# Four normalising activations moved ahead of the gate activations on ScalarE

## The chip, the cores and the metric

The kernel runs on one core of a Trainium2 chip. The metric is the device time of one execution in microseconds (us). Every number here is of float32 work. The core has a matrix engine (TensorE, PE in the rows; PEld is its weight load), VectorE (DVE), ScalarE (ACT), GpSimd (POOL) and a queue that issues transfers (SyncE, SP). Each engine runs its own list of instructions in the order written and waits on semaphores.

## The reference

A macaron block on x of shape (8, 1024, 256): a gated recurrent feed-forward, an attention-like part with a gated delta rule over 16 heads, and the same feed-forward again, each on a normalised input and added to x.

```
x = x + 0.5 * ffn(layernorm(x))
x = x + attn(layernorm(x))
x = x + 0.5 * ffn(layernorm(x))

def ffn(x):                       # a recurrence over the first axis, c of width 256
    def step(c, xt):
        ft = sigmoid(xt @ wf.T + c @ uf.T + bf)
        it = sigmoid(xt @ wi.T + c @ ui.T + bi)
        gt = tanh(xt @ wc.T + c @ uc.T + bc)
        return ft * c + it * gt
    return tanh(x @ wo.T + c_final @ uo.T + bo)

def attn(x):
    static_out = x @ W.T
    k = rmsnorm(x per head) * k_norm_w;  q = k;  v = -static_out
    S = lam*S;  S += beta * k (outer) (v - k^T S);  o = q^T S     # along 1024 tokens
    return layernorm(static_out + o) * o_norm_w + o_norm_b
```

The first axis has length 8, so the feed-forward's recurrence has 8 steps for each token, and all tokens are independent. The delta rule's state S runs along the 1024 tokens.

## The kernel before

The tokens are cut into 8 blocks of 128. For each block the recurrence takes 8 steps (`TILE = 8`). The first feed-forward (`ff`) goes over blocks 0 to 7, then the second (`fg`) over blocks 0 to 7. One loop counts steps through both: `for i in range(JOIN, END)`, i from 48 to 130, is the second half of the program (`second_pe`, `second_act`, `second_dve`, `second_pool`, `second_sp`), and t = i mod 8 is the step within its block. `step_of(i)` names the feed-forward, block and step.

Into the second half the 64 hops of the delta rule's state are woven, one a step, from i = 49 to 112. A hop is a set of 32 small matmuls with the state `zbd` (`hop_states_pe`, L1058), a copy `e` by ScalarE (`hop_act`, L1084), another 32 matmuls (`hop_update_pe`, L1075), and the state written again in two parts, by ScalarE (`state_act`, L1092) and VectorE (`state_dve`, L1099). The work that prepares attention blocks ("pieces", ordered by the table `PERIOD`) fills the steps up to about i = 81.

One step of the recurrence in the second half is:

- TensorE: hop matmuls (L1058), the recurrent matmuls of the gates f and i (L445, weights `u`, input `cst`), hop update (L1075), the recurrent matmuls of gate g (L445), then in advance the input matmuls of the next step (L445 on `ffn_rows` or `kg_rows`) with the pieces between them. Before the first of these it waits for `fi_read`, as they write the bank that the sigmoids read (L439); before those of gate g it waits for `g_read` (L441). In a block's last step, t = 7, the output matmuls L512 stand in their place (`pe_h`): the first pair waits for `fi_read` (L504), the second for `g_read` (L507).
- ScalarE: copy `e`, 4 sigmoids (L462, their end raises `fi_read`), 4 state activations (L1092), 2 tanh (L469, their end raises `g_read`), then the rest.
- VectorE: `fc` (L484), its part of the state (L1099), `ig` (L488), the new `cst` (L490), then the rest.

After each group of 8 hops an attention block n is finished by `post_dve`, `post_act` and `post_pool`. `post_of(i)` gives the block n and the stage u of it: i = 57 + 8n + u. At u = 1 VectorE takes the row statistics of the attention output, at u = 2 (t = 3) it works out the coefficients of its layer norm (`coefficients_bn`: 8 aggregations L89, then a chain of 12 small operations L57 to L65 that ends with L95, whose end raises `found`). At u = 3 (t = 4) ScalarE applies the norm to 8 tiles (L107, `ln3.apply`) and GpSimd multiplies and adds each (L1165, L1167). At u = 5 (t = 6) VectorE takes the statistics (L83) and the coefficients (L89 to L95) of the norm in front of the second feed-forward, and at u = 6 (t = 7) ScalarE applies them to 8 tiles (`fg.ln.apply`, again L107); the transposes L405 read them. `LayerNorm.apply` waits for `found` once ahead of its tiles. `post_act(act, i, half)` does 4 of the 8 tiles a call; it is called twice in each step i, and does something at u = 3 and u = 6 alone, so at 16 places of the program. They are called Y0 to Y7 (u = 3 of block n) and X0 to X7 (u = 6 of block n) below. Hops run beside all of them but Y7 and X7, which come after the last hop.

Of the kernel before, what the change touches and what calls it, by code (L numbers as in the profile page):

```python
# [27 lines left out]
class Link:  # L28
# [13 lines left out]
    def wait_pos(self):  # L42
        wait_pos(self.eng, self.sem, self.at)
# [116 lines left out]
def hop_at(i):  # L160

    s = i - FIRST_HOP
    return s if 0 <= s < HOPS else None
# [92 lines left out]
def build(nc, x, weights, cols, rows, lanes, out):  # L256
    ctx = ExitStack()
    with ctx:
# [619 lines left out]
        def pieces(eng, b, names, prep, solve):  # L878

            for behind, name in names:  # L880
                if 0 <= b.n - behind < NB:
                    prep(eng, b.n - behind, name)
                    solve(eng, b.n - behind, name)
# [195 lines left out]
        def hop_act(act, s):  # L1079

            j, a = divmod(s, 2)
            act.wait_ge(ks_full, s + 1)
            wait_pos(act, aligned[a], 16 * Q * j)
            act.copy(es[a], E_BANK).then_inc(e_done, 1)  # L1084

        def state_act(act, s):
            if s == HOPS - 1:
                return
            act.wait_ge(kte_full, s + 1)
            for c in range(SETS):  # L1090
                rows, cols = slice(64 + 32 * (c // 2), 96 + 32 * (c // 2)), slice(HD * c, HD * c + HD)
                act.activation(zbd[rows, C:2 * C, cols], S_BANKS[rows, :, cols], ACT.Copy,  # L1092
                               scale=mask4[rows, c:c + 1]).then_inc(z_done, 1)
# [23 lines left out]
        def post_of(i):  # L1117

            n, u = divmod(i - FIRST_HOP - AT_POST, TILE)
            return (Block(n), u) if 0 <= n < NB else (None, None)  # L1120
# [22 lines left out]
        def post_act(act, i, half):  # L1143
            b, u = post_of(i)
            if b is None:
                return
            tiles = range(4 * half, 4 * half + 4)
            if u == 3:
                ln3.apply(act, b.n, xn, xn, tiles)
            elif u == 6:  # L1150
                fg.ln.apply(act, b.n, xn, xt[b.p], tiles)
# [18 lines left out]
        def step_of(i):  # L1170

            b, t = divmod(i, TILE)
            if b < NB:
                return ff, Block(b), t
            return (fg, Block(b - NB), t) if b < 2 * NB else (None, None, t)

        def ending(i):

            b, t = divmod(i, TILE)
            if t != 0 or i == JOIN or b > 2 * NB:  # L1180
                return None, None
            return (ff, Block(b - 1)) if b <= NB else (fg, Block(b - 1 - NB))

        def starting(i):

            f, b, t = step_of(i + 1)
            return (f, b) if f is not None and t == 0 else (None, None)

        def period_of(i, part):
            b, t = divmod(i, TILE)  # L1190
            return Block(b), PERIOD[t][part]
# [37 lines left out]
        def second_act(act):  # L1229
            for i in range(JOIN, END):  # L1230
                f, b, t = step_of(i)
                s = hop_at(i)
                old, done = ending(i)
                new, nxt = starting(i)
                if s is not None:
                    hop_act(act, s)
                if t == 0 and f is not None:
                    if i == SECOND:
                        act.wait_ge(ff.h_full, 4 * NB)
                    f.act_front(act, b, (2,))  # L1240
                if f is not None:
                    f.act_step(act, b, t, (0,))
                    if t == 0:
                        f.act_front(act, b, (3,))
                if s is not None:
                    state_act(act, s)
                if f is not None:
                    f.act_step(act, b, t, (1,))
                post_act(act, i, 0)
                if done is not None:  # L1250
                    for j in (2, 3) if old is ff else range(4):
                        old.act_h(act, done, j)
                for part in range(4):
                    pieces(act, *period_of(i, part), prep_act, solve_act)
                post_act(act, i, 1)
                if t == 7:
                    for part in (1, 3):
                        pieces(act, Block(i // TILE), CLOSE[part], prep_act, solve_act)
                if nxt is not None:
                    if i == SECOND - 1:  # L1260
                        act.wait_ge(ff.h_full, 4 * (NB - 1) + 2)
                    if new is fg and nxt.n == 1:
                        act.wait_ge(kg_out, 64 * NB)
                    new.act_front(act, nxt, (0, 1))
                if t == 7 and f is ff:
                    for j in (0, 1):
                        ff.act_h(act, b, j)
# [224 lines left out]
        with nc.Block() as block:  # L1492
            @block.sync
            def _(sp):
                first_sp(sp)
                second_sp(sp)

            @block.vector
            def _(dve):
                first_dve(dve)  # L1500
                second_dve(dve)

            @block.gpsimd
            def _(pool):
                first_pool(pool)
                second_pool(pool)

            @block.scalar
            def _(act):
                first_act(act)  # L1510
                second_act(act)

            @block.tensor
            def _(pe):
                first_pe(pe)
                second_pe(pe)
# [29 lines left out]
```

## Time and profile before

| | |
|---|---|
| median of 3 runs | 1401.43 us (1396.9 to 1405.32) |
| profiled execution, its own time | 1405.32 us |
| its span | 1403.5 us |
| mean granted clock of TensorE | 0.973 of full |
| busy share: PE, PEld, DVE, ACT, POOL | 92%, 84%, 62%, 47%, 19% |

The busy shares are means over the span. The second half of the program fills the span from about 605 us on. In the timeline each row has the start, the time taken, the engine, the line, output and inputs, and a count where equal instructions were merged; what stands in brackets is the idle time of that engine just ahead of the row and who ended it. A float32 matmul shows as two rows of the count, so x24 of L445 is 12 matmuls.

### The profile page before, as it was taken

To read this page: it belongs to the slowest core of one execution; us is meant where nothing else is said; L and a number is where in the kernel's file an instruction comes from. 1 tells how busy PE (TensorE), PEld (TensorE's weight loads), DVE (VectorE), ACT (ScalarE), POOL (GpSimd) and SP (SyncE) were. 2 spreads that over 40 slices of the span, in tenths; PEclk is the share of its full clock that TensorE was granted. 3 is DMA by queue.
4 is the path that set the end of the run, shared out by engine and by line. 5 is a ranking of instruction groups with operands and counts; after the bars stand their busy time and mean duration, and the time that the engine had idled before them with its cause. 6 is when DMAs were issued, how large, how long until landed. Compare 5 with 4: busy or idle time off the path is not lost.

```text
span 1403.5 us, 58092 instructions
## 1 busy us (share of the span) xinstructions
PE 1293.8 (92%) x25763; PEld 1180.3 (84%) x25763; DVE 871.6 (62%) x2147; ACT 666.3 (47%) x1623; POOL 269.6 (19%) x350
## 2 busy tenths in 40 slices
PE   4999999999999999988899888999899999999987
PEld 3989898988989988877878787888898989898886
DVE  2656796866868757659656874764454646464632
ACT  2234444353543535553554455455365665565432
POOL 0022211131111300203501250140130505040500
PEclk9999999999999999999989999999999999999999
DMA  4011111202112123233223221522423333243000
GB/s 143 1 53 39 47 34 70 72 33 77 62 65 79 56 77 90 72 98 117 64 63 125 69 79 54 164 81 66 145 90 113 96 110 99 92 120 107 5 31 30
DMA packets 72378, 108.36 MB, mean 77 GB/s; under 512 B 12352, under 2 KB 49472, under 8 KB 70080
## 3 DMA queue, kind: packets, MB, share of 16 engines
q1 hardware_dynamic: 72128, 104.65, 23.0%
q8 instruction: 203, 3.33, 1.0%
q14 instruction: 47, 0.39, 0.1%
HBM read 53.74 MB, written 50.86 MB: 75 GB/s over the span
## 4 chain that ended last, share of the span: by engine, by line
PE 70%; DVE 17%; ACT 6%; issue 4%; DVEq 0%; ACTq 0%
PE ps L445 38%; PE ps L512 7%; PE ps L868 6%; PE ps L1058 4%; PE ps L1075 3%; PE ps L675 3%; ACT gates L462 2%; PE ps L704 2%; DVE prod L790 2%; ACT zbd L1092 2%; DVE inv L793 2%; PE ps L405 2%; DVE ln_bn L83 2%; DVE hs L526 1%; PE ps L684 1%
## 5 line engine op out<-in xcount | busy, mean ns | idle before, releaser
L445 PE MATMUL ps<-cst,wt 128*128 128x128 f32 x2688 | 357.0, 286 | 7.0 <-DVE cst L490 6.4
L445 PEld LDWEIGHTS ps<-cst,wt 128*128 128x128 f32 x2688 | 324.0, 196 | 19.3 <-DVE cst L490 7.4
L445 PE MATMUL ps<-ffn_rows,wt 128*128 128x128 f32 x2304 | 302.9, 283 | 11.3 <-DVE hs L526 4.6
L445 PEld LDWEIGHTS ps<-ffn_rows,wt 128*128 128x128 f32 x2304 | 279.7, 196 | 21.9 <-issue 13.6
L462 ACT ACTIVATE gates<-ps,colv 128x128 f32<-128x128 f32 x448 | 127.7, 368 | 230.2 <-PE ps L445 229.9
L484 DVE TENSOR_TENSOR fc<-gates,cst 128x256 f32<-128x256 f32 x112 | 52.9, 472 | 243.0 <-ACT gates L462 243.0
L1161 POOL TENSOR_TENSOR ffn_rows<-ffn_rows,rowv 128x256 f32<-128x256 f32 x64 | 52.7, 858 | 356.2 <-DMA ffn_rows<-x_scratch 356.2
L868 PEld LDWEIGHTS ps<-inv_cols,kv 32*32 32x32 f32 x8192 | 84.9, 106 | 34.2 <-issue 15.2
L868 PE MATMUL ps<-inv_cols,kv 32*32 32x32 f32 x8192 | 100.4, 195 | 13.9 <-issue 9.1
L1092 ACT ACTIVATE zbd<-ps,mask 32x256 f32<-32x256 f32 x252 | 103.8, 457 | 11.2 <-PE ps L1075 8.2
L445 PE MATMUL ps<-kg_rows,wt 128*128 128x128 f32 x768 | 96.5, 279 | 6.5 <-DVE hs_more L526 3.5
L445 PEld LDWEIGHTS ps<-kg_rows,wt 128*128 128x128 f32 x768 | 89.6, 192 | 10.5 <-issue 5.8
L512 PE MATMUL ps<-wt,ffn_rows 128*128 128x256 f32 x384 | 93.6, 386 | 4.0 <-DVE hs L526 3.4
L83 DVE BATCH_NORM_STATS2 ln_bn<-ffn_rows 128x6 f32<-128x256 f32 x256 | 86.6, 412 | 14.0 <-ACT sc L1465 13.5
L101 POOL TENSOR_SCALAR key_rows<-ffn_rows,ln_stats 128x256 f32<-128x256 f32 x64 | 39.3, 627 | 281.5 <-PE ps L839 265.0
L488 DVE TENSOR_TENSOR ig<-gates 128x256 f32<-128x256 f32 x128 | 61.6, 481 | 46.7 <-ACT gates L469 43.2
L1058 PE MATMUL ps<-zbd,xsb 128*32 128x64 f32 x4096 | 84.4, 237 | 3.4 <-issue 3.3
L1058 PEld LDWEIGHTS ps<-zbd,xsb 128*32 128x32 f32 x4096 | 74.3, 149 | 14.9 <-issue 9.7
L650 POOL TENSOR_TENSOR kg_rows<-key_rows,g_tok 128x512 f32<-128x512 f32 x32 | 46.9, 1496 | 188.4 <-DVE key_rows L604 188.4
L512 PEld LDWEIGHTS ps<-wt,ffn_rows 128*128 128x128 f32 x384 | 69.5, 190 | 16.2 <-DVE hs L526 4.5
L1084 ACT COPY e<-ps 128x512 f32<-128x512 f32 x64 | 37.4, 584 | 95.8 <-PE ps L1058 95.8
L1099 DVE TENSOR_TENSOR zbd<-ps,mask 64x1024 f32<-64x1024 f32 x63 | 76.2, 1210 | 7.9 <-PE ps L1075 7.9
(123 smaller groups left out, 1793.7 us busy)
## 6 DMA issues: line engine op xcount, KB each, us to landing
xs_scratch<-xs_out SPq DMA_DIRECT2D x32, 512.0 KB, 3.6
xsb<-xs_scratch SPq DMA_DIRECT2D x256, 64.0 KB
ffn_rows<-x SPq DMA_DIRECT2D x32, 256.0 KB, 3.5
x_scratch<-ffn_rows SPq DMA_DIRECT2D x32, 256.0 KB, 2.7
kg_scratch<-kg_rows SPq DMA_DIRECT2D x32, 256.0 KB, 2.8
kgb<-kg_scratch SPq DMA_DIRECT2D x256, 32.0 KB, 2.2
e_scratch<-e SPq DMA_DIRECT2D x256, 32.0 KB
ffn_rows<-e_scratch SPq DMA_DIRECT2D x8, 1024.0 KB, 6.3
```

Of the source, the lines that this page charges most:

```text
L83: link(dve.bn_stats(stats[:, b, 0:6], src[:, b, :]))
L445: mm = pe.matmul(banks[g][:, col:col + P], wt[:, w, k, m * P:(m + 1) * P], rhs, start=(x in (0, FI)), stop=(k == KT - 1 and (t == 0 or x > ...
L462: a = act.activation(gates[q][:, g, m * P:(m + 1) * P], fi[:, g * D + m * P:g * D + (m + 1) * P], ACT.Sigmoid, bias=bias[:, g, m:m + 1])
L484: a = dve.tensor_tensor(fc, gates[q][:, 0, :], cst, ALU.mult)
L488: dve.tensor_tensor(ig, gates[q][:, 1, :], gates[q][:, 2, :], ALU.mult).then_inc(self.products, 1)
L512: mm = pe.matmul(h_b[j][:, e * D:(e + 1) * D], self.xnT[b.n % len(self.xnT)][:, k, 2 * j + e, :], wt[:, WO, k, :], start=(e == 0 and k == ...
L650: pool.tensor_tensor(kg_rows.rearrange("p (b h d) -> p b h d", h=H, d=HD)[:, 2 * r:2 * r + 2, :, :], key_rows.rearrange("p (b h d) -> p b ...
L868: mm = pe.matmul(dst.ps[32 * c:32 * c + 32, 32 * k:32 * k + 32], kv_of(n)[tok, lane, :], invT[tok, lane, :], start=True, stop=True, skip_g ...
L1058: mm = pe.matmul(E_BANK[32 * g:32 * g + 32, 64 * kk:64 * kk + 64], xs_cols[:, k // C, k % C, C * a:C * a + 2 * C], zbd[:, k, :], start=Tru ...
L1092: act.activation(zbd[rows, C:2 * C, cols], S_BANKS[rows, :, cols], ACT.Copy, scale=mask4[rows, c:c + 1]).then_inc(z_done, 1)
L1099: dve.tensor_tensor(zbd[0:64, 0:C, :].rearrange("p k (c d) -> p k c d", c=SETS), S_BANKS[0:64, :, :].rearrange("p k (c d) -> p k c d", c=S ...
L1161: pool.tensor_tensor(xt[p][:, r, :], xt[p][:, r, :], rowv[:, 2, :], ALU.add).then_inc(post_done, 1)
```

## The change

In `second_act` the call of `post_act` for the first 4 tiles moves from behind the tanh of the step to right behind the hop's copy, ahead of the sigmoids. The call for the other 4 tiles stays. Nothing else changes.

```diff
                 if s is not None:
                     hop_act(act, s)
+                post_act(act, i, 0)
                 if t == 0 and f is not None:
...
                 if f is not None:
                     f.act_step(act, b, t, (1,))
-                post_act(act, i, 0)
                 if done is not None:
```

The instructions of TensorE, VectorE, GpSimd and SyncE stand in the same order as before. On ScalarE the same 1142 rows stand in another order at the 16 places. First ScalarE at X3, the last step of the second feed-forward's block 1, before:

```order
L1084 COPY e<-ps 128x512 [waits p2_aligned0,p2_ks_full]
L462 ACTIVATE gates<-ps,colv 128x128 [waits f2_c_done,f2_fi_full]
L462 ACTIVATE gates<-ps,colv 128x128 x3
L1092 ACTIVATE zbd<-ps,mask 32x16x16 [waits p2_kte_full]
L1092 ACTIVATE zbd<-ps,mask 32x16x16 x3
L469 ACTIVATE gates<-ps,colv 128x128 [waits f2_g_full]
L469 ACTIVATE gates<-ps,colv 128x128
L107 ACTIVATE ffn_rows<-ffn_rows,ln_stats 128x256 [waits f2_ln_found]
L107 ACTIVATE ffn_rows<-ffn_rows,ln_stats 128x256 x3
```

The same place in the changed kernel, on ScalarE:

```order
L1084 COPY e<-ps 128x512 [waits p2_aligned0,p2_ks_full]
L107 ACTIVATE ffn_rows<-ffn_rows,ln_stats 128x256 [waits f2_ln_found]
L107 ACTIVATE ffn_rows<-ffn_rows,ln_stats 128x256 x3
L462 ACTIVATE gates<-ps,colv 128x128 [waits f2_c_done,f2_fi_full]
L462 ACTIVATE gates<-ps,colv 128x128 x3
L1092 ACTIVATE zbd<-ps,mask 32x16x16 [waits p2_kte_full]
L1092 ACTIVATE zbd<-ps,mask 32x16x16 x3
L469 ACTIVATE gates<-ps,colv 128x128 [waits f2_g_full]
L469 ACTIVATE gates<-ps,colv 128x128
```

The wait for `f2_ln_found` now stands ahead of the sigmoids, the state activations and the tanh; the other four L107 stay behind the tanh. VectorE, whose L95 raises that semaphore, has this order in both kernels around the same place:

```order
L61 TENSOR_TENSOR ln_stats<-ln_stats 128x8 [waits f2_ln_found]
L63 SCALAR_TENSOR_TENSOR ln_stats<-ln_stats 128x8 [waits f2_ln_found]
L65 SCALAR_TENSOR_TENSOR ln_stats<-ln_stats 128x8 [waits f2_ln_found]
L95 SCALAR_TENSOR_TENSOR ln_stats<-ln_bn,ln_stats 128x8 [waits f2_ln_found]
L484 TENSOR_TENSOR fc<-gates,cst 128x256 [waits f2_c_done,f2_fi_read]
L1099 TENSOR_TENSOR zbd<-ps,mask 64x1024 [waits p2_kte_full]
```

Nothing moved here: the last operations of the coefficients' chain stand ahead of the L484 with which the step t = 7 begins. Last, ScalarE at X7 of the changed kernel, where no hop is left:

```order
L107 ACTIVATE ffn_rows<-ffn_rows,ln_stats 128x256 [waits f2_ln_found]
L107 ACTIVATE ffn_rows<-ffn_rows,ln_stats 128x256 x3
L462 ACTIVATE gates<-ps,colv 128x128 [waits f2_c_done,f2_fi_full]
L462 ACTIVATE gates<-ps,colv 128x128 x3
L469 ACTIVATE gates<-ps,colv 128x128 [waits f2_g_full]
L469 ACTIVATE gates<-ps,colv 128x128
L107 ACTIVATE ffn_rows<-ffn_rows,ln_stats 128x256 [waits f2_ln_found]
L107 ACTIVATE ffn_rows<-ffn_rows,ln_stats 128x256 x3
```

Before, all eight L107 stood behind the two L469 there; now four of them open the step.

## Rows read from the trace of the kernel before

**Rows 1.** The page, chain that ended last: share of each engine.

```profile
PE 70%; DVE 17%; ACT 6%; issue 4%; DVEq 0%; ACTq 0%
```

**Rows 2.** The source view of L107: durations in ns, who waited for it.

```profile
L107 ACT ACTIVATE ffn_rows<-ffn_rows,ln_stats x136: 583/593/630, 19.3 to 1333.6; 128x256 f32<-128x256 f32 x136
...
  POOL ffn_rows L1165: 87.3, 9
```

**Rows 3.** Timeline at X3: start us, us, engine, line, operation [idle before].

```profile
1046.95 1.14 ACT L462 ACTIVATE gates<-ps,colv 128x128 f32<-128x128 f32 x4 [1.38 <-PE ps L445]
...
1048.92 0.17 DVE L95 SCALAR_TENSOR_TENSOR ln_stats<-ln_bn,ln_stats 128x8 f32<-128x8 f32 x1
1048.93 3.62 PE L512 MATMUL ps<-wt,ffn_rows 128*128 128x256 f32 x16
...
1049.81 0.62 ACT L469 ACTIVATE gates<-ps,colv 128x128 f32<-128x128 f32 x2
```

**Rows 4.** Timeline at Y6.

```profile
1244.18 1.14 ACT L462 ACTIVATE gates<-ps,colv 128x128 f32<-128x128 f32 x4 [1.37 <-PE ps L445]
...
1246.16 2.84 PE L445 MATMUL ps<-kg_rows,wt 128*128 128x128 f32 x24
...
1247.29 0.17 DVE L95 SCALAR_TENSOR_TENSOR ln_stats<-ln_bn,ln_stats 128x8 f32<-128x8 f32 x1
...
1248.98 1.22 PE L1058 MATMUL ps<-zbd,xsb 128*32 128x64 f32 x64
```

**Rows 5.** Timelines of ScalarE and VectorE at Y4 and Y5.

```profile
1097.52 1.14 ACT L462 ACTIVATE gates<-ps,colv 128x128 f32<-128x128 f32 x4 [1.36 <-PE ps L445]
...
1099.49 0.17 DVE L95 SCALAR_TENSOR_TENSOR ln_stats<-ln_bn,ln_stats 128x8 f32<-128x8 f32 x1
...
1170.86 1.14 ACT L462 ACTIVATE gates<-ps,colv 128x128 f32<-128x128 f32 x4 [1.37 <-PE ps L445]
...
1170.57 0.65 DVE L95 SCALAR_TENSOR_TENSOR ln_stats<-ln_bn,ln_stats 128x8 f32<-128x8 f32 x1
```

**Rows 6.** Timeline at Y7 and X7.

```profile
1309.16 1.14 ACT L462 ACTIVATE gates<-ps,colv 128x128 f32<-128x128 f32 x4 [5.25 <-PE ps L445]
...
1309.82 0.17 DVE L95 SCALAR_TENSOR_TENSOR ln_stats<-ln_bn,ln_stats 128x8 f32<-128x8 f32 x1
...
1310.35 2.94 PE L445 MATMUL ps<-ffn_rows,wt 128*128 128x128 f32 x24 [0.34 <-ACT gates L462]
...
1327.05 1.14 ACT L462 ACTIVATE gates<-ps,colv 128x128 f32<-128x128 f32 x4 [4.31 <-PE ps L445]
...
1329.96 0.17 DVE L95 SCALAR_TENSOR_TENSOR ln_stats<-ln_bn,ln_stats 128x8 f32<-128x8 f32 x1
...
1332.29 1.09 PE L405 MATMUL ps<-ident,ffn_rows 128*128 128x128 f32 x8 [0.33 <-ACT ffn_rows L107]
```

**Rows 7.** Timeline at Y0 and the step after it.

```profile
679.29 3.69 PE L675 MATMUL ps<-wt,key_cols 128*128 128x256 f32 x16 [0.17 <-ACT zbd L1092]
679.69 2.07 ACT L107 ACTIVATE ffn_rows<-ffn_rows,ln_stats 128x256 f32<-128x256 f32 x4
...
684.42 0.85 DVE L61 TENSOR_TENSOR hs<-rms 128x128 f32<-128x128 f32 x1
...
686.84 0.29 DVE L61 TENSOR_TENSOR hs<-rms 128x128 f32<-128x128 f32 x1
...
690.14 1.00 PE L851 MATMUL ps<-ident,inv 128*128 128x128 f32 x4 [3.20 <-DVE inv_cols L801]
...
691.07 1.94 PE L1058 MATMUL ps<-zbd,xsb 128*32 128x64 f32 x64
```

**Rows 8.** Timeline of VectorE's inverse steps ahead of Y2.

```profile
907.03 0.61 DVE L790 TENSOR_TENSOR prod<-inv 128x432 f32<-128x432 f32 x1
...
912.74 1.02 DVE L790 TENSOR_TENSOR prod<-inv 128x432 f32<-128x432 f32 x1
```

**Rows 9.** Windows: five engines' busy us (instructions), PEclk, DMA share, GB/s.

```profile
690.00:694.00 4.00, 3.86 (x73) 3.36 (x74) 2.81 (x4) 0.86 (x2) 3.84 (x5) 0.57 0.02 4
```

## The prediction

> **What bounds the kernel now.** I read the page's chain first: 70% of the time that ended last is TensorE's, 17% VectorE's, 6% ScalarE's [rows 1]. ScalarE is idle half the span, so what four more activations cost depends on where they stand. Then the view of L107: one takes 593 ns, and GpSimd's multiplications waited for it 87.3 us in all over nine waits [rows 2]. That looks like an invitation to start it sooner. But GpSimd is busy 19% of the span, so the next question is who waits for GpSimd, and at the places of this change nothing in the timeline does. Last the timeline, step by step, at the 16 places. At X3 the reader is to see a step in which TensorE goes from L445 to L512 without a gap while ScalarE has 1.38 us idle between the copy and the sigmoids, and VectorE ends L95 (`found`) at 1048.92 + 0.17 = 1049.09, long after the sigmoids began at 1046.95 [rows 3]. The norm's coefficients are late there, later than the place to which their reader moves.
>
> **The change part by part.** Sixteen times four L107 move ahead of 4 sigmoids, 4 state activations and 2 tanh. No work is added and no queue but ScalarE's is touched. Four L107 take 2.07 us [rows 7]; since the last is 0.59 long [rows 2] they follow each other every (2.07 - 0.59)/3 = 0.49, so they put off what stands behind by 4 x 0.49 = 1.97. There are two cases.
>
> If `found` is already up, the four fill the 1.38 us of idle time and put the sigmoids off by the rest: 1.97 - 1.38 - 0.1 of the overlap with the copy's end, about 0.5 us. If `found` is not up, ScalarE stands still in front of L107 with the sigmoids behind it, and these start at the end of L95 + 0.05 for the semaphore + 1.97. Behind the sigmoids stand the state activations (the next hop's L1058 waits for them) and the tanh; TensorE waits for `fi_read` and `g_read`, and VectorE for both to make `cst`.
>
> *X3 to X6.* New start of the sigmoids: 1049.09 + 0.05 + 1.97 = 1051.11, against 1046.95: 4.16 late. They end at 1052.25, so L512 starts at 1052.30 and not 1048.93: 3.37. Its second half, 3.62/2 = 1.8 later at 1054.1, needs the tanh, which end at 1049.81 + 0.62 + 4.16 = 1054.59: another 0.55. Sum 3.9 [rows 3]. The pattern stands at X3, X4, X5 and X6 with `found` and sigmoids within 0.05 us of the same distance: 4 x 3.9 = **15.7**.
>
> *Y6.* VectorE's chain meets GpSimd's additions there and ends at 1247.46. Sigmoids at 1249.48 instead of 1244.18: 5.30. They end at 1250.62; L445 x24 starts at 1250.67 instead of 1246.16: 4.5. After two thirds of it (1.9 us, 1252.55) gate g's matmuls need the tanh, put off by 5.3 too, and wait some 0.45 more [rows 4]: **4.95**. *Y4 and Y5* by the same steps, with the same slack between the sigmoids' end and L445 (1246.16 - 1245.32, 0.8) [rows 4]: found 1099.66 and 1171.22, sigmoids late by 4.16 and 2.38, TensorE by 3.85 and 2.05 [rows 5]: **5.9**.
>
> *Y7, X7.* No hop covers anything, and TensorE's L445 follows the sigmoids at once. Y7: 1309.99 + 2.02 = 1312.01 against 1309.16: 2.85. X7: 1330.13 + 2.02 = 1332.15 against 1327.05: 5.1, less the 0.33 of idle time that L405 has already: 4.8 [rows 6]. **7.6** together.
>
> *Y3, X0, X1, X2.* `found` is up. The sigmoids go 0.5 late at three of them, most of it inside the 0.8 us of slack; I take **0.2** for all four, and bound them by 0 and 4 x 0.5 = 2.
>
> *Y0, Y1.* `found` is up too. L675 waits for the state activations as it is, so TensorE loses 0.5 at once [rows 7]. Against it, GpSimd starts about 4.9 us sooner (the 3.5 from the sigmoids' start to the end of the tanh, and the 1.38 of idle time [rows 3]) and its first eight operations leave the stretch in which VectorE's chain of small operations runs: one of 128 columns takes 0.85 beside GpSimd and 0.29 without [rows 7], and five are so touched, about 2 us of a chain on which TensorE waits 3.20 us. Part returns as the same contention on `fc`, `ig` and `cst` earlier. From -3.2 (the wait gone) to +0.5; I take -0.8 each, **-1.6**.
>
> *Y2.* `found` comes shortly before the sigmoids, so these go late by between 0.5 (found ready) and 2.0 (found just then); most of it hides behind the slack of 0.8 and VectorE's own lateness in this step. But GpSimd now runs beside the eight inverse steps (L790, L793) that stand ahead of VectorE's state part, on which L851 waits. A step of 432 columns takes 1.02 beside GpSimd and 0.61 alone [rows 8]; for eight of 112 to 352 columns I scale the 0.41 to about 0.23 each: **+1.8**, bounds 0 and 8 x 0.41 = 3.3. The Trainium skill (GPSIMD Engine Reference, Key points) says that GpSimd shares its SBUF interfaces with VectorE, and that VectorE instructions with two SBUF inputs contend. By that rule this term stands; without it the sum would be 1.8 lower. The two rows agree with it.
>
> Sum: 15.7 + 4.95 + 5.9 + 7.6 + 0.2 - 1.6 + 1.8 = **34.5 us**.
>
> *The clock.* TensorE now stands idle 2.9 to 5.4 us in a row at eight places (X3 to X7, Y4, Y6, Y7). After the 3.20 us wait at 690.14 the granted clock over 690 to 694 is 0.57 [rows 9], so mostly the lower level of 1.2 GHz, and the hop's L1058 takes 1.94 instead of 1.22 [rows 4, 7]. I price a gap at this 0.7, as part of a longer slow stretch is hidden behind the wait for the tanh: 8 x 0.7 = **5.6**. Bounds: 0, and twice the 0.7 with L445 slow too, 11. The Trainium skill (TensorE: Matmul & The Clock Gate, HAM oscillation) says that a wait between bursts can throttle the engine so that each burst then starts cold, every time round. By that rule all eight gaps pay, 40 us in all; without it 34.5.
>
> Sum with the clock: 40 us. The profiled execution took 1405.3, so 1445.4; it stood 3.9 above the median of the runs, so the time predicted is **1441 us**, 2.8% more.
>
> **The rivals.** (a) The waits come as above but the clock stays up, since TensorE is busy right up to each gap in the late steps, unlike at 690: 1401.4 + 34.5 = 1436. (b) The waits are partly made good: the tiles behind the tanh are fewer, so the next copy and the gates' reads come sooner, and VectorE's coefficients come ahead of the first late step by some us. Were only the ready-made X and Y7 terms real and Y4 to Y6 absorbed: 1401.4 + 23 = about 1424. Against it: TensorE shows no gap from one step to the next that could take it up. (c) Faster: GpSimd's earlier start is what counts. It decides if `found` is up at all places, or if ScalarE can start the sigmoids while L107 waits. Then nothing is paid but 0.5 at a few places, and Y0 and Y1 give back up to 3.2 each with the slow clock behind them (0.7): 1401.4 - 7.8 + 2 = about 1395. For it speak the 87.3 us of GpSimd's waits; against it the ends of L95, after the sigmoids' start at nine places, and the 16 rows of ScalarE that stand in written order. (d) Nothing: the moved tiles fit the idle time, 1401. Same evidence against it. (e) Each gap brings a long slow stretch, in which also the recurrent L445 run at half rate, and contention takes its upper bound: 34.5 + 11 + 3 = 49, so 1450 or more.
>
> **How the numbers follow.** My forecast (waits and clock) 50%; (a) 25%; (b) 8%; (c) 4%; (d) 4%; (e) 9%. The range reaches from a little below (b) to above (e): 1420 to 1454. A change of 0.5% (7 us) is about what a measurement of this kernel can tell from none. Faster takes (c): 0.04; same takes (d): 0.04; the rest is slower: 0.92.
>
> **What would show it.** In the changed kernel's trace L107 x4 at the late places starts right after L95 and carries an idle time of 3 to 5 us on ScalarE with L95 as releaser; L445 or L512 carries 2.9 to 5 us with the sigmoids L462 as releaser, at X3 to X7, Y4, Y6, Y7, and 1.6 at Y5; the steps between are as long as before. At Y0 and Y1 the wait on L801 shrinks from 3.2. The granted clock dips behind these gaps. It is wrong if the sigmoids start before L95 ends, if L95 itself comes sooner than by these steps, or if the total shift from X3 on to the end is under 25 us.

## The result and the profile after

| | before | changed |
|---|---|---|
| median of 3 runs | 1401.43 us | 1448.78 us (1444.2 to 1451.89) |
| ratio | | 1.0336 [1.027, 1.0403] |
| profiled execution, its span | 1405.32, 1403.5 | 1437.1, 1435.3 |
| mean granted clock | 0.973 | 0.972 |

The change makes the kernel 3.4% slower, 47 us. The two profiled executions stand only 32 us apart: the one of before was the slowest of its runs, the one of after the fastest. Where the rest is hidden is told below. Two kernels of the next section, the wait alone and the order alone, were profiled in a slow execution (1784 and 1420 us), so their times come from their other executions.

The page of the changed kernel, share of each engine in the chain that ended last:

```profile
PE 63%; DVE 20%; ACT 10%; issue 5%; DVEq 0%; ACTq 0%
```

This answers [rows 1]: TensorE's share fell by 7 points, VectorE's and ScalarE's rose by 3 and 4. TensorE works as long as before but now waits for a chain through VectorE's coefficients and ScalarE. The source view of L107, which answers [rows 2], what its engine waited for and who waited for it (us, times):

```profile
L107 ACT ACTIVATE ffn_rows<-ffn_rows,ln_stats x136: 583/592/612, 18.9 to 1360.7; 128x256 f32<-128x256 f32 x136
...
  DVE ln_stats L95: 43.8, 10
...
  POOL ffn_rows L1165: 78.1, 10
```

The duration of one L107 is unchanged (592 ns). ScalarE now stands idle 43.8 us in front of L107, in ten waits; in the kernel before the same view had 7.3 us in two. GpSimd's waits fell by just 9 us, so most of the early start that the move seems to offer GpSimd is not there.

The timeline at X3, which answers [rows 3] (start, us, engine, line, [idle before]):

```profile
1033.54 0.58 ACT L1084 COPY e<-ps 128x512 f32<-128x512 f32 x1 [2.55 <-PE ps L1058]
...
1037.46 0.17 DVE L95 SCALAR_TENSOR_TENSOR ln_stats<-ln_bn,ln_stats 128x8 f32<-128x8 f32 x1
1037.66 2.07 ACT L107 ACTIVATE ffn_rows<-ffn_rows,ln_stats 128x256 f32<-128x256 f32 x4 [3.53 <-DVE ln_stats L95]
1039.63 1.10 ACT L462 ACTIVATE gates<-ps,colv 128x128 f32<-128x128 f32 x4
...
1040.79 5.41 PE L512 MATMUL ps<-wt,ffn_rows 128*128 128x256 f32 x16 [3.16 <-ACT gates L462]
...
1042.46 0.62 ACT L469 ACTIVATE gates<-ps,colv 128x128 f32<-128x128 f32 x2
```

Read it downward: `found` (L95), then the four L107, then the sigmoids, then TensorE, each right at the end of the one above it. TensorE had no gap here before. The L512 x16 behind the gap takes 5.41 us against 3.62.

The granted clock (the number after the busy times) over the stretch ahead of X3 and the stretch from there on, first in the kernel before, then in the changed kernel:

```profile
600.00:1030.00 430.00, 389.04 (x9959) 346.74 (x9952) 270.04 (x607) 215.31 (x496) 89.68 (x109) 0.94 0.29 94
1030.00:1403.00 373.00, 348.17 (x5662) 322.98 (x5661) 189.29 (x475) 193.59 (x511) 81.19 (x109) 1.00 0.26 81
```

```profile
600.00:1030.00 430.00, 390.70 (x10206) 348.40 (x10205) 277.52 (x613) 221.21 (x515) 102.48 (x120) 0.97 0.30 96
1030.00:1435.00 405.00, 350.61 (x5405) 323.15 (x5404) 187.87 (x470) 187.22 (x491) 71.81 (x96) 0.96 0.23 71
```

The equal mean clocks of the table hide two movements. In the late steps the clock was whole before and is 0.96 now. Ahead of X3 it was higher in the execution of the changed kernel, 0.97 against 0.94; thirteen profiled executions of this study lie between 0.92 and 0.98 there, so I take this for chance. Two whole executions are then not a good measure, and I compare two points instead: the hop's copy (L1084) at X3, and the end.

| execution | against | copy at X3 | shift there | shift of the span | lost from X3 on |
|---|---|---|---|---|---|
| changed | before | 1033.54 | -11.5 | +31.8 | 43.3 |
| changed, second | before, second | 1033.70 | -7.5 | +43.7 | 51.2 |

The second pair is two more profiled executions of the same kernels (copy of before at 1041.20, spans 1399.5 and 1443.2). The other executions below are held against this second one of before. Two executions of one kernel with nothing changed from X3 on (Y0 and Y1 alone moved) stood at -3.1 and +7.0 at that point, 10 us apart, and lost +0.1 and -0.6 behind it. The kernel before differs from itself by 3.8 us at X3 (1044.99 and 1041.20). Even at the hop's copy of Y0, the first place that any edit moves, twelve profiled executions whose programs are alike up to there stand between 669.59 and 681.18 us. So the start of the program scatters by 10 us and more, while a stretch from X3 on that is left as it was repeats within 0.9 us (357.7 to 358.6 in five executions). The two executions of the changed kernel lose 43.3 and 51.2 there; why these differ by 8 us is told below.

### The profile page after: what moved, and what is told of

Read it like the earlier page. It is cut to its first block, busy times and chain, and to the rows that moved or that the text cites. A ratio compares the mean times of both kernels' runs of the same rounds, so it can differ in the third digit from the quotient of the medians.

```text
span 1435.3 us, 58092 instructions
## 1 busy us (share of the span) xinstructions
PE 1298.4 (90%) x25763; PEld 1182.9 (82%) x25763; DVE 877.4 (61%) x2147; ACT 666.4 (46%) x1623; POOL 273.0 (19%) x350
## 4 chain that ended last, share of the span: by engine, by line
PE 63%; DVE 20%; ACT 10%; issue 5%; DVEq 0%; ACTq 0%
PE ps L445 33%; PE ps L512 8%; PE ps L868 6%; PE ps L1058 4%; ACT gates L462 3%; ACT zbd L1092 3%; PE ps L675 3%; DVE ln_bn L83 2%; PE ps L1075 2%; PE ps L704 2%; DVE prod L790 2%; DVE inv L793 2%; ACT ffn_rows L107 2%; PE ps L405 2%; DVE hs L526 1%
## 5 line engine op out<-in xcount | busy, mean ns | idle before, releaser
L445 PE MATMUL ps<-cst,wt 128*128 128x128 f32 x2688 | 355.0, 284 | 8.1 <-DVE cst L490 6.4
L445 PEld LDWEIGHTS ps<-cst,wt 128*128 128x128 f32 x2688 | 321.8, 195 | 20.2 <-DVE cst L490 7.4
L445 PE MATMUL ps<-ffn_rows,wt 128*128 128x128 f32 x2304 | 303.2, 283 | 16.8 <-ACT gates L462 7.3
L445 PEld LDWEIGHTS ps<-ffn_rows,wt 128*128 128x128 f32 x2304 | 279.8, 196 | 28.0 <-issue 13.5
L484 DVE TENSOR_TENSOR fc<-gates,cst 128x256 f32<-128x256 f32 x112 | 56.3, 503 | 266.1 <-ACT gates L462 265.8
L445 PE MATMUL ps<-kg_rows,wt 128*128 128x128 f32 x768 | 101.1, 287 | 14.1 <-ACT gates L462 9.7
L512 PE MATMUL ps<-wt,ffn_rows 128*128 128x256 f32 x384 | 97.4, 397 | 14.5 <-ACT gates L462 11.3
L445 PEld LDWEIGHTS ps<-kg_rows,wt 128*128 128x128 f32 x768 | 93.8, 199 | 18.5 <-ACT gates L462 10.6
L512 PEld LDWEIGHTS ps<-wt,ffn_rows 128*128 128x128 f32 x384 | 71.8, 196 | 28.3 <-ACT gates L462 13.0
L107 ACT ACTIVATE ffn_rows<-ffn_rows,ln_stats 128x256 f32<-128x256 f32 x136 | 70.3, 592 | 43.8 <-DVE ln_stats L95 43.8
L650 POOL TENSOR_TENSOR kg_rows<-key_rows,g_tok 128x512 f32<-128x512 f32 x32 | 50.5, 1605 | 187.9 <-DVE key_rows L604 187.9
L1058 PE MATMUL ps<-zbd,xsb 128*32 128x64 f32 x4096 | 82.4, 233 | 4.0 <-issue 4.0
L1058 PEld LDWEIGHTS ps<-zbd,xsb 128*32 128x32 f32 x4096 | 72.6, 148 | 15.1 <-issue 9.9
L1084 ACT COPY e<-ps 128x512 f32<-128x512 f32 x64 | 37.4, 585 | 98.7 <-PE ps L1058 98.7
```

Source lines behind the costliest of these rows:

```text
L107: act.activation(dst[:, b, :], src[:, b, :], ACT.Identity, bias=self.nm[:, b:b + 1], scale=self.rs[:, b:b + 1]).then_inc(self.applied, 1)
L445: mm = pe.matmul(banks[g][:, col:col + P], wt[:, w, k, m * P:(m + 1) * P], rhs, start=(x in (0, FI)), stop=(k == KT - 1 and (t == 0 or x > ...
L484: a = dve.tensor_tensor(fc, gates[q][:, 0, :], cst, ALU.mult)
L512: mm = pe.matmul(h_b[j][:, e * D:(e + 1) * D], self.xnT[b.n % len(self.xnT)][:, k, 2 * j + e, :], wt[:, WO, k, :], start=(e == 0 and k == ...
L650: pool.tensor_tensor(kg_rows.rearrange("p (b h d) -> p b h d", h=H, d=HD)[:, 2 * r:2 * r + 2, :, :], key_rows.rearrange("p (b h d) -> p b ...
L1058: mm = pe.matmul(E_BANK[32 * g:32 * g + 32, 64 * kk:64 * kk + 64], xs_cols[:, k // C, k % C, C * a:C * a + 2 * C], zbd[:, k, :], start=Tru ...
```

## The experiments

**The Y places alone and the X places alone.** The moved call is made under a condition, with the other half at its old place; the second kernel has 6 for 3.

```diff
+                if post_of(i)[1] == 3:
+                    post_act(act, i, 0)
...
-                post_act(act, i, 0)
+                if not (post_of(i)[1] == 3):
+                    post_act(act, i, 0)
```

> Only the four tiles at the Y places (attention output, step t = 4) are moved ahead of the sigmoids; those at the X places stay behind the tanh. My theory (the late coefficients hold the sigmoids): from the trace of the changed kernel Y4 costs 4.8, Y5 3.0, Y6 6.9, Y7 3 to 4 and Y2 1.7 us, Y0 and Y1 give back 2 to 5 together, so +13 to +17 over before, about 1416. TensorE waits on the sigmoids L462 at Y4 to Y7 only. Rival (every moved group of four costs the same, about 3 us, whether found is up or not): 8 of 16 groups, +24, about 1425.

> Only the four tiles at the X places (input norm of the second feed-forward, step t = 7) are moved. My theory: X3 to X6 cost 3.9 each with the clock up and 5.0 where it drops, X7 4.7 to 6, X0 to X2 about 0.4 in all, so +21 to +26, about 1425. The gain ahead of 1030 us that the changed kernel's trace shows should be missing here, if it comes from Y0 and Y1. Rival (that gain is the clock's phase, not the change): the same gain may stand in any trace. Rival (all 16 groups cost alike): the same +24 as for the Y places alone.

Measured: Y alone 1421.72 us, ratio 1.013 [1.0089, 1.017]; X alone 1430.49, ratio 1.0178 [1.0129, 1.0227]. Together 3.1% against 3.4% of the whole change: within the intervals the two halves add up. From X3 on they lose 21.3 us (copy 1041.73, span 1421.3) and 28.0 (1030.94, 1417.2), together 49.3, beside 43.3 and 51.2 of both. Y alone cost more than the 13 to 17 us expected: at its Y5 `found` came 4.71 us behind the copy and not 3.30, as in the trace from which the expectation was worked out. The times alone come near to allowing that all sixteen groups cost alike (24 us a half); the traces rule it out, as the groups at Y3 and X0 to X2 cost next to nothing (below). And X alone came to X3 10.3 us ahead of the second execution of before although no Y place was moved in it, against what was expected. So an early copy at X3 is no evidence of a gain.

**Y0 and Y1 alone.** The condition is `post_of(i)[1] == 3 and post_of(i)[0].n < 2`.

> Only Y0 and Y1, where found is up long before, are moved. My theory: GpSimd starts some 5 us sooner, VectorE's chain of small operations is free of it and TensorE's 3.2 us waits on L801 shrink, so 1 to 3 us each: 1396 to 1400, -2 to -5. Rival (GpSimd's start is of no account, the gain seen in the trace is the clock's): 1401 and the wait on L801 still 3.2. Rival (any moved tile delays the sigmoids): +1 to +2.

> The kernel with Y0 and Y1 alone moved, again, on the chip of the run with GpSimd held back. If its gain is real: ratio 0.991 to 0.998 again, 1393 to 1399. If it was chance of the clock: 0.998 to 1.003.

Measured: 1396.48 us, ratio 0.9943 [0.9917, 0.9969], and on another chip 1398.97, ratio 0.996 [0.993, 0.999]. Both intervals lie below 1: these two moves make the kernel faster than before, by 0.4 to 0.6%, and by its middle ratios this is the fastest kernel of the study. TensorE at Y0 in this kernel, which answers [rows 7]:

```profile
684.38 0.23 DVE L57 TENSOR_SCALAR hs<-rms 128x128 f32<-128x128 f32 x1
...
684.90 0.29 DVE L61 TENSOR_TENSOR hs<-rms 128x128 f32<-128x128 f32 x1
...
689.18 0.72 PE L851 MATMUL ps<-ident,inv 128*128 128x128 f32 x4 [1.40 <-DVE inv_cols L801]
...
689.82 1.21 PE L1058 MATMUL ps<-zbd,xsb 128*32 128x64 f32 x64
```

The first L61 takes 0.29 and not 0.85, the wait on L801 is 1.40 and not 3.20, and the hop's L1058 behind it runs in 1.21 and not 1.94. The changed kernel shows 1.41 and 1.23 there.

**Y0 and Y1 moved, GpSimd held back.** Is it GpSimd's early start, or ScalarE's new order?

```diff
             if u == 3:
+                f, fb, t = step_of(i)
+                if n < 2:
+                    pool.wait_ge(f.g_read, 8 * fb.n + t + 1)
                 for r in range(8):
```

> Y0 and Y1 alone have their four L107 moved, as in the fastest kernel so far (ratio 0.9943), but GpSimd may not start its first multiplication there before the tanh of the step have ended, so it runs about where it ran before the change. Theory: the gain at Y0 and Y1 comes from GpSimd having finished before VectorE's chain of small operations (L57, L61), so here it goes: wait on L801 about 3.2 us again at Y0, L61 0.85 again in its first rows, time 1399 to 1404, ratio 0.998 to 1.003. Rival: the gain comes from ScalarE's new order itself (its second part of the step is four L107 shorter), so the time stays at 1395 to 1398.

Measured: ratio 1.0003 [0.9974, 1.0031], with 0.996 [0.993, 0.999] for the unheld kernel on the same chip. These intervals still overlap a little, so the trace at Y0 has to decide:

```profile
686.27 0.55 DVE L57 TENSOR_SCALAR hs<-rms 128x128 f32<-128x128 f32 x1
...
687.65 0.72 DVE L61 TENSOR_TENSOR hs<-rms 128x128 f32<-128x128 f32 x1
...
692.84 0.71 PE L851 MATMUL ps<-ident,inv 128*128 128x128 f32 x4 [3.06 <-DVE inv_cols L801]
...
693.48 1.77 PE L1058 MATMUL ps<-zbd,xsb 128*32 128x64 f32 x64
```

The wait is back at 3.06, the slow operations and the slow L1058 with it, though ScalarE has its new order. From the copy at Y0 to the next it is 18.59 us, as in the kernel before (18.73), and not 16.70 as without the hold. So the gain is GpSimd being out of VectorE's way.

**The wait alone.** All tiles stay at their old places; ScalarE only waits for `found` ahead of the sigmoids at the 16 places.

```diff
                     hop_act(act, s)
+                pb, pu = post_of(i)
+                if pb is not None and pu in (3, 6):
+                    act.wait_ge((ln3 if pu == 3 else fg.ln).found, (pb.n + 1) * LN_OPS)
```

> All tiles stay where they were before; alone the wait for the coefficients (found) is put ahead of the sigmoids at the 16 places. My theory: the sigmoids start at the end of L95 instead of 1.97 later than that. X3 to X6: 2.2 late, TensorE 1.4 and then 0.5 for the tanh, 1.9 each; Y4 1.9, Y5 about 1, Y6 3.5, Y7 0.9, X7 2.8: +17 to +19, about 1419. Gaps of TensorE stay under 3 us, so few slow stretches are added. Rival (the work ahead of the sigmoids is the price, not the wait): within 2 us of before.

Measured: ratio 1.0146 [1.0067, 1.0225], +20 us against the +17 to +19 expected, with an interval from 9 to 32. The wait by itself makes up somewhat under half of the loss by the middle value, and between a fifth and two thirds by the interval. The rest comes with the 1.97 us of tiles behind it, which also lengthen the gaps of TensorE; how it divides between the two, no run shows.

**The order alone.** The tiles are moved at all 16 places but take their scale and bias from two columns that are ready from the start. This kernel leaves out the row's own mean and variance for the first four tiles of both norms, so its result is not that of the reference; the amount of work and its order are kept.

```diff
+            if u == 3 and half == 0:
+                act.wait_ge(ln3.bn_done, 16 * b.n + 8)
+                for r in tiles:
+                    act.activation(xn[:, r, :], xn[:, r, :], ACT.Identity, bias=mask[:, 1:2],
+                                   scale=mask[:, 0:1]).then_inc(ln3.applied, 1)
...
+                post_act(act, i, 0)
```

> The changed order, but the four early tiles take their scale and bias from two columns that are ready from the start, and wait only for data that is long there; so the first half of the tiles of both norms is not normalised by the row's own numbers. The wait on the coefficients is gone, the work and the order stay. My theory: no late place is left, +0.5 us at most where the tiles do not fit the idle time, the gains of Y0 and Y1 stay: 1395 to 1403. Rival (the activations themselves, in that position, are what costs): 1425 to 1449.

Measured: 1402.58 us, ratio 1.0002 [0.997, 1.0033]. So the new order without the wait costs nothing in sum, and the loss of the change needs the wait. It does not show the gain of Y0 and Y1 either. Its trace has their shorter hops (16.73 and 16.72 us), and waits on VectorE that the kernel before has not, or has shorter: L851 at Y2 3.65 us (0.99 before), L1058 at Y4 0.90 and at Y5 1.33, each for L1099, with GpSimd now running beside VectorE ahead of it. That is where the gain seems to go; it rests on one trace, and no run separates it.

**The gaps filled.** The changed kernel, with 12 (at three places 9, 16 or 18) matmuls into an unused bank ahead of TensorE's wait at X3 to X7 and Y4 to Y7. TensorE waits as long, but works while it does. (Where a row here or below has fewer instructions than its place, the view ended inside it.)

```diff
+                if pb is not None and pb.n >= 3 and pu in (3, 6):
+                    for _ in range(FILLER.get((pb.n, pu), 12)):
+                        pe.matmul(ps[7][:, 0:P], wt[:, WF, 0, 0:P], wt[:, WF, 1, 0:P], start=True, stop=True,
+                                  skip_group_check=True)
```

> The changed kernel, with matmuls of two constant weight tiles into an unused bank (9 to 18 a place, 12 at most of them, their result is read by nobody) on TensorE ahead of its wait for the sigmoids at X3 to X7, Y4 to Y7. They take 0.235 us each, so 2.1 to 4.2 us, less than each gap. My theory: TensorE is busy through the gap, the clock stays up in the late steps, and L512 behind the gap takes 3.6 and not 5.4 us: 6 to 14 us less than the changed kernel beside it, 1435 to 1442. Rival (the clock's dips have nothing to do with these gaps): no difference, or some us more.

> The changed kernel again, for a second trace and as partner of the filled one on the same chip. Both theories of the late steps: 1444 to 1452. If the gain of 11 us ahead of 1030 us belongs to the change, it is there again; if it is the clock's phase, the shift at that point differs by several us.

Measured on one chip: filled 1441.28 us, ratio 1.0289 [1.0212, 1.0366]; the changed kernel again 1447.83, ratio 1.0322 [1.026, 1.0383]. The kernel before, again, came to 0.9984 [0.9941, 1.0027] of itself. The two intervals overlap, so the times alone do not prove that filling helps. The traces show it. X3 in the filled kernel, and in a second block its windows from X3 on:

```profile
1049.20 2.84 PE L1221 MATMUL ps<-wt 128*128 128x128 f32 x24
1049.38 2.07 ACT L107 ACTIVATE ffn_rows<-ffn_rows,ln_stats 128x256 f32<-128x256 f32 x4 [3.52 <-DVE ln_stats L95]
1051.36 1.11 ACT L462 ACTIVATE gates<-ps,colv 128x128 f32<-128x128 f32 x4
...
1052.52 1.99 PE L512 MATMUL ps<-wt,ffn_rows 128*128 128x256 f32 x8 [0.47 <-ACT gates L462]
...
1054.87 1.35 PE L512 MATMUL ps<-wt,ffn_rows 128*128 128x256 f32 x5 [0.36 <-ACT gates L469]
```

```profile
1030.00:1438.00 408.00, 377.74 (x5897) 351.04 (x5895) 191.37 (x475) 193.97 (x509) 76.22 (x103) 0.99 0.24 75
```

ScalarE waits the same 3.52 us, the filler (L1221) covers TensorE's gap, and the first eight L512 take 1.99 us, full speed. The clock from X3 on is 0.99, against 0.96 in the changed kernel's first execution and 0.94 in its second:

```profile
1030.00:1440.00 410.00, 356.48 (x5407) 328.58 (x5405) 191.11 (x470) 187.69 (x492) 71.46 (x96) 0.94 0.23 69
```

From X3 on the filled kernel loses 34.5 us (copy 1045.27, span 1438.1) and the unfilled one 43.3 and 51.2. A part of this, 1.7 and 4.5 us, is that `found` came sooner at Y4 to Y6 in this execution; that is no work of the filler. The filled one came to X3 11.6 us later than the second execution of the unfilled, although the two are the same program up to there; so their spans differ by only 5.1 us. A filler also has a price where the gap turns out short: at Y6 `found` came just 1.35 us behind the copy, the 16 matmuls (3.74 us) outlasted the wait, and the hops fall back by 3.3 us where 1.1 was due.

**Why `found` is late at Y4 to Y6.** At X3 to X6 L95 ends 4.1 us behind the start of the hop's copy in every trace. At Y4, Y5 and Y6 the same distance was:

| execution | Y4 | Y5 | Y6 |
|---|---|---|---|
| before | 4.09 | 2.32 | 5.23 |
| before, second | 4.77 | 5.13 | 2.29 |
| changed | 4.28 | 3.30 | 5.14 |
| changed, second | 5.16 | 5.21 | 5.16 |

Y5 in the second execution of before:

```profile
1164.10 5.55 POOL L1161 TENSOR_TENSOR ffn_rows<-ffn_rows,rowv 128x256 f32<-128x256 f32 x8 [53.51 <-DMA ffn_rows<-x_scratch]
1164.31 0.57 DVE L57 TENSOR_SCALAR ln_stats<-ln_bn 128x8 f32<-128x8 f32 x1
...
1166.29 0.65 DVE L63 SCALAR_TENSOR_TENSOR ln_stats<-ln_stats 128x8 f32<-128x8 f32 x1
...
1169.91 0.17 DVE L63 SCALAR_TENSOR_TENSOR ln_stats<-ln_stats 128x8 f32<-128x8 f32 x1
...
1170.31 0.17 DVE L95 SCALAR_TENSOR_TENSOR ln_stats<-ln_bn,ln_stats 128x8 f32<-128x8 f32 x1
```

and in the first:

```profile
1169.78 2.77 POOL L1161 TENSOR_TENSOR ffn_rows<-ffn_rows,rowv 128x256 f32<-128x256 f32 x4 [55.66 <-DMA ffn_rows<-x_scratch]
1169.86 0.67 DVE L65 SCALAR_TENSOR_TENSOR ln_stats<-ln_stats 128x8 f32<-128x8 f32 x1
```

GpSimd's eight additions start when a transfer lands. One operation of VectorE's chain takes 0.17 us alone and 0.65 beside them. If the transfer lands at the chain's start, eight of its operations are slow; if near its end, two. So what I had read off for Y5 was one draw. The last experiment but one takes the draw away: in the changed kernel the additions wait for `found` from block 3 on.

```diff
             if u == 2:
+                if n >= 3:
+                    pool.wait_ge(ln3.found, (n + 1) * LN_OPS)
                 pool.wait_ge(x1_in[p], b.landed)
```

> The changed kernel (all 16 places moved), and from block 3 on GpSimd's eight additions of the attention step (L1161) may not start before VectorE's coefficients of that block are found. Theory: at Y4, Y5 and Y6 the coefficients are late because up to nine of the chain's twelve small operations take 0.65 us beside GpSimd and 0.17 us alone. Without it L95 ends 1.3 us after the start of the hop's copy and not 4.1 to 5.2, so the sigmoids are late by 1.4 us there and not by 4.2 to 5.3, and TensorE by about 1.1 and not by 4 to 5: 3 x 3.4 = 10 us less, and the slow clock behind these three gaps (1 us each) with it. Against that stand the additions, which now meet VectorE's fc, ig and cst (0.42 each, partly hidden). Time 1434 to 1442, ratio 1.023 to 1.030. Rival: the lateness comes from where VectorE stands in its own list; then L95 ends as late as before and the time stays at 1444 to 1452.

Measured: 1437.62 us, ratio 1.0235 [1.0193, 1.0277], against 1.0322 [1.026, 1.0383] of the changed kernel's second measurement, on another chip: about 12 us less. The intervals touch, but its trace shows where the time went. Y5:

```profile
1181.59 0.59 ACT L1084 COPY e<-ps 128x512 f32<-128x512 f32 x1 [2.53 <-PE ps L1058]
...
1182.79 0.17 DVE L95 SCALAR_TENSOR_TENSOR ln_stats<-ln_bn,ln_stats 128x8 f32<-128x8 f32 x1
1182.99 1.59 ACT L107 ACTIVATE ffn_rows<-ffn_rows,ln_stats 128x256 f32<-128x256 f32 x3 [0.81 <-DVE ln_stats L95]
```

L95 ends 1.37 us behind the start of the copy, and 1.39 and 1.36 at Y4 and Y6. ScalarE waits 0.81 and no longer 2.75 to 4.7. The hop copies fall back by 1.0 us at each of the three. Of the two theories the one of contention stands.

The hold is not free everywhere. In the last block it pushes GpSimd's work, and with it the statistics and coefficients of X7, back:

```profile
1357.18 2.08 ACT L107 ACTIVATE ffn_rows<-ffn_rows,ln_stats 128x256 f32<-128x256 f32 x4 [9.04 <-DVE ln_stats L95]
...
1360.33 5.86 PE L512 MATMUL ps<-wt,ffn_rows 128*128 128x256 f32 x16 [7.02 <-ACT gates L462]
```

In the changed kernel this wait of TensorE at X7 is 4.65 us.

**The same hold in the fastest kernel** (Y0 and Y1 moved, additions behind `found` in all blocks):

> Y0 and Y1 alone moved (0.9943 and 0.996 in two measurements), and GpSimd's additions L1161 held behind the coefficients in all eight blocks. Theory: in this kernel no sigmoid waits for the coefficients at Y4 to Y6, and TensorE has no gap there, so a shorter chain gains nothing and the additions merely move beside other VectorE work: ratio 0.992 to 1.000. If the chain did hold up fc and through it TensorE (L484 starts 2 us after the sigmoids' end at Y4 to Y7), up to 1 us a block comes back: 0.988 to 0.992.

Measured: ratio 0.9976 [0.9947, 1.0005]. The shorter chain gains nothing where no sigmoid waits for it: the two hops from Y4 on take 16.25 us in its trace and 16.24 in the second of before. And the late coefficients of X7 cost here too: L405 waits 3.75 us for L107 and not 0.33, and the program behind the last hop's copy takes 131.7 us and not 125.9. By the middle ratios the kernel without the hold (0.9943 and 0.996) stays the fastest, though the intervals overlap.

## Why the prediction held, and which of its terms did not

The direction and the mechanism held, and the time was 8 us short of the 47 lost. Three terms of the loss were too small (Y4 to Y6, Y2 and the clock), and so was the one gain.

**X3 to X6, 3.9 each.** Right. L107 carries 3.53, 3.52, 3.53 and 3.54 us of idle time, L512 3.16, 3.15, 3.15 and 3.17. At X5, where the clock stayed up, the shift of the hop copies is 3.92, and the second half of L512 waits for the tanh as worked out:

```profile
1206.72 1.99 PE L512 MATMUL ps<-wt,ffn_rows 128*128 128x256 f32 x8 [3.15 <-ACT gates L462]
...
1209.07 1.99 PE L512 MATMUL ps<-wt,ffn_rows 128*128 128x256 f32 x8 [0.35 <-ACT gates L469]
```

**Y4 to Y6, 10.85 together.** The working is right and its input was not fixed. With `found` d us behind the start of the copy, the three terms were all d - 0.25 within 0.03; where d was cut to 1.37 the places cost 1.0. But d hangs on a transfer: by the d of the changed kernel's two traces the sum is 12.0 and 14.8. The step that failed took `found` at 1099.66, 1171.22 and 1247.46 for fixed times. The 0.65 of the one L95 [rows 5], where the same operation takes 0.17 elsewhere, said that something else was running beside it.

**Y7 and X7, 2.85 and 4.8.** The waits are there. At Y7, which answers [rows 6]:

```profile
1332.04 2.07 ACT L107 ACTIVATE ffn_rows<-ffn_rows,ln_stats 128x256 f32<-128x256 f32 x4 [6.11 <-DVE ln_stats L95]
1334.02 1.11 ACT L462 ACTIVATE gates<-ps,colv 128x128 f32<-128x128 f32 x4
...
1335.18 4.46 PE L445 MATMUL ps<-ffn_rows,wt 128*128 128x128 f32 x24 [3.14 <-ACT gates L462]
```

TensorE's idle time rose from 0.34 to 3.14, by 2.8. At X7 the wait stands in front of L512 and not of L405, 4.65 us long. In the filled kernel both places together cost 6.6, where 7.65 was predicted.

**The clock, 0.7 a gap at eight gaps, 5.6.** The cause is right, the size too small. What is lost from X3 on, less the waits by these steps, leaves 7.9 us in the first pair (43.3 - 15.7 - 12.0 - 7.65) and 13.0 in the second (51.2 - 15.7 - 14.8 - 7.65), over nine gaps with Y5: 0.9 and 1.4 each. In the filled kernel nearly nothing is left: its d are 4.74, 4.95 and 1.35, so 34.5 - 15.7 - 10.3 - 7.65 = 0.9, and that holds the filler's own price at Y6 as well. The step that failed took the price from the small hop matmuls behind one gap of Y0 [rows 7, 9]; here the costly L512 and L445 stand behind it (5.41 against 3.62). The windows of the changed kernel over the gap at X3 and the 5 us behind it:

```profile
1036.00:1041.00 5.00, 1.84 (x48) 1.58 (x38) 1.58 (x10) 3.32 (x9) 0.00 (x0) 1.00 0.32 91
1041.00:1046.00 5.00, 5.00 (x16) 4.07 (x16) 2.18 (x4) 3.99 (x10) 0.00 (x0) 0.66 0.00 1
```

TensorE is busy 1.84 of the first 5 us at the full clock, then all of the next 5 at 0.66: the lower level of 1.2 GHz for most of it. The drop comes behind the gap, when the work is back. At X5 of the same trace it did not come. Rival (a), in which the clock stays up, is ruled out by the windows. The Trainium skill (TensorE: Matmul & The Clock Gate, HAM oscillation) describes a loop in which a wait ahead of every burst throttles the engine, so that each burst starts cold. The first trace of the changed kernel agrees at seven of its nine gaps; X5 (L512 x8 in 1.99 us right behind its gap) and Y5 differ.

**Y0 and Y1, -0.8 each.** Too small; the mechanism was named and its size was not believed. From the copy at Y0 to the next one it is 18.73 us in the kernel before (674.35 to 693.08) and 16.72 in the changed one (673.58 to 690.30): -2.0. The two traces of the kernel with Y0 and Y1 alone show 16.70 and 16.74. At Y1 the copies move up by 2.0 to 3.4. Together some -4 to -5.4, inside the bound of -6.4, and in the times -5.6 to -8. The step that failed let the contention that returns on `fc`, `ig` and `cst` eat most of the gain. It does return (L484 0.85 and not 0.42), and TensorE's wait ahead of L675 grew, but only from 0.17 to 0.95.

**Y2, +1.8.** The place and the waiter are right. Two of the eight inverse steps, and what waits for them, in the changed kernel:

```profile
912.14 0.52 DVE L790 TENSOR_TENSOR prod<-inv 128x352 f32<-128x352 f32 x1
...
917.82 0.68 DVE L793 TENSOR_TENSOR inv<-inv,prod 128x112 f32<-128x112 f32 x1
...
920.11 1.14 PE L851 MATMUL ps<-ident,inv 128*128 128x128 f32 x8 [2.37 <-DVE zbd L1099]
```

Seven of the eight are slowed by 0.40 to 0.41 each, 2.8 us, where the scaled 0.23 gave 1.8. The operation of 112 columns pays as much as one of 432 [rows 8]: 0.28 to 0.68. The scaling by columns was the wrong step. TensorE's wait grew by less, from 0.99 to 2.37, as the first of the slow steps fill slack. In the five hops behind the copy at Y2 the changed kernel falls back by 1.6 us in the first pair of traces (920.64 to 982.41 before, 911.27 to 974.62 now), and by 2.9 to 4.9 in four other traces with Y2 moved, some of it slow clock; so the 1.8 stands at the low end of what it costs.

**Y3, X0, X1, X2, 0.2.** Nothing that can be told from none: the hop copies of the X kernel move by 0.4 at X2, those of the Y kernel by 0.1 at Y3.

**The sum.** The short Y waits (1 to 4 us), the clock (2 to 7) and Y2 (up to 3) were missed on one side, Y0 and Y1 (2 to 4) on the other. They largely cancelled, so a time off by 8 us does not say that each term was right. Rival (e), at 49 us, came nearer to the measured 47 than the forecast's 40. Its price of the clock, 11, lies inside the 7.9 to 13.0 found. Its picture is only half right: the matmuls right behind a gap run slow, but the recurrent L445 take their usual 2.05 and 1.16 us. Rival (b) is out, as Y4 to Y6 cost at least their full price. Rivals (c) and (d) did not decide, but (c)'s mechanism, GpSimd's earlier start, is real and is what Y0 and Y1 gain by.

What stays open is whether the order alone loses the gain of Y0 and Y1 only through the waits named above, what draws the clock at single gaps, and how much the change moves the point X3. The profiles of the changed kernel came there 7.5 and 11.5 us early, more than the -4 to -5.4 of Y0 and Y1 less Y2's cost explains. But the filled kernel, the same program up to there, came 4.1 us late against the second execution of before, so most of this is scatter.

## What to carry to other kernels

Before work is moved ahead on an engine that executes in order, look for the semaphore in front of it, and compare when that rises with when the instructions it now stands ahead of used to start; here the waits at nine places follow from those two numbers. Then ask for each place alone: two of sixteen moves made the kernel faster, by about half a percent, and a condition on the block keeps those. And read a duration that is unlike its neighbours' as a sign that a time hangs on another engine's phase, which the next execution may draw differently.

## What the hardware showed that was not expected

- GpSimd beside VectorE costs VectorE a nearly fixed time per operation, not a share: 0.17 to 0.65 us at 8 columns, 0.29 to 0.85 at 128, 0.28 to 0.68 at 112, 0.61 to 1.02 at 432. So a chain of tiny operations suffers most: nearly 4 times its length. In the second execution of before, VectorE's slow operations at Y5 start 0.68 us apart and GpSimd's eight additions 0.69 apart, so the two engines may be taking turns, one operation each; no run tests that. VectorE's copy from PSUM (L801, 512 columns) took 1.40 us with GpSimd beside it and without.
- A wait of TensorE of 3.15 to 3.2 us between full-speed fp32 work was followed by a lower granted clock at X3 and not at X5 of the same trace. A dozen small matmuls (9 to 18 a place) into an unused bank during the wait kept the clock from X3 on at 0.99.
- An early part of the program that no edit touches differs by up to 11.6 us between executions. From X3 on, a part left unchanged repeats within 0.9 us, but the two executions of the changed kernel differ by 8 us there, 2.8 of it through `found` at Y4 to Y6 and the rest through the clock.
